# Attention turns and output products in 32-column tiles; output weights waited for at first use

## The edit

The turns become ordinary products with the identity, each of 32 output rows in a 32-column tile, and no longer `transpose`. The turn of values multiplies only by the columns of the identity that are used (68 of 128). The turn of maxima covers 64 of 128 rows. The sums of four row tiles are padded with zeros to 32 columns each and are put below one another in a 128x128 tile; the output weights stand four times in a tile of zeros, so that an output product contracts over 128 rows, in four 32-column tiles. Both `wo` and `zs` are therefore cleared by GpSimd first, and `wo` takes 12 small loads in place of 3. The wait for `wo` moves from TensorE's entry to the output products.

```diff
@@ -104,3 +104,2 @@
 SUM_STEP = 5
-ZR = DH + 2
 QKD = 16 * 2 * len(TERMS)
@@ -746,5 +745,5 @@
         z1 = sb("z1", [P, TT, DH])
-        zs = [sb(f"zs{v}", [P, KT, ZR]) for v in range(2)]
-        zT = sb("zT", [ZR, CH])
-        wo = sb("wo", [ZR, D])
+        zs = [sb(f"zs{v}", [P, KT, COLS]) for v in range(2)]
+        zT = sb("zT", [P, P])
+        wo = sb("wo", [P, TT, D])
         fs = [sb(f"fs{v}", [P, 2, D]) for v in range(2)]
@@ -758,3 +757,5 @@
         ones_landed = [shared["ones_landed0"]] + [sem(f"ones_landed{u}") for u in range(1, 3)]
+        wo_cleared = sem("wo_cleared")
         wo_loaded = sem("wo_loaded")
+        zs_cleared = sem("zs_cleared")
         pv_cleared = sem("pv_cleared")
@@ -816,5 +817,9 @@
                     put_ones(sp, shared["ones"], ks[u], ones_landed[u])
-                sp.dma_start(wo[0:DH], WO).then_inc(wo_loaded, 16)
-                sp.dma_start(wo[DH:DH + 1], bO.rearrange("(a n) -> a n", a=1)).then_inc(wo_loaded, 16)
-                sp.dma_start(wo[DH + 1:DH + 2], b2.rearrange("(a n) -> a n", a=1)).then_inc(wo_loaded, 16)
+                sp.wait_ge(wo_cleared, 1)
+                for t in range(TT):
+
+                    r = COLS * t
+                    sp.dma_start(wo[r:r + DH, t], WO).then_inc(wo_loaded, 16)
+                    sp.dma_start(wo[r + DH:r + DH + 1, t], bO.rearrange("(a n) -> a n", a=1)).then_inc(wo_loaded, 16)
+                    sp.dma_start(wo[r + DH + 1:r + DH + 2, t], b2.rearrange("(a n) -> a n", a=1)).then_inc(wo_loaded, 16)
                 for v in range(2):
@@ -888,2 +893,6 @@
 
+                nc.gpsimd.memset(wo[:], 0.0).then_inc(wo_cleared, 1)
+                for v in range(2):
+                    nc.gpsimd.memset(zs[v][:], 0.0).then_inc(zs_cleared, 1)
+                pool.wait_ge(zs_cleared, 2)
                 for v in range(2):
@@ -923,4 +932,3 @@
                         act.wait_ge(z_added, g - 1)
-                    z = sc[i % 3][:].rearrange("p (t h w) -> p t h w", t=TT, h=GH)
-                    nc.scalar.activation(zw[g % 2][:], z[:, :, :, 0:VW], ACT.Copy).then_inc(sc_done, 1)
+                    nc.scalar.activation(zw[g % 2][:].rearrange("p t h w -> p (t h w)"), sc[i % 3][:, 0:TT * GH * VW], ACT.Copy).then_inc(sc_done, 1)
 
@@ -936,3 +944,3 @@
                     act.wait_ge(sc_ready, i + 1)
-                    nc.scalar.activation(zT[:], sc[i % 3][0:ZR], ACT.Copy).then_inc(sc_done, 1)
+                    nc.scalar.activation(zT[:], sc[i % 3][:, 0:P], ACT.Copy).then_inc(sc_done, 1)
 
@@ -953,2 +961,4 @@
             def _(pe):
+                used = ident[:].rearrange("p (h w) -> p h w", h=GH)[:, :, 0:VW]
+
                 def score_bank(job):
@@ -1006,3 +1016,5 @@
                     pe.wait_ge(negm_ready, 2 * n + w + 1)
-                    pe.transpose(to[:, 0:P], negm[:], ident[:]).then_inc(sc_ready, 1)
+                    for r in range(0, GH * KT, COLS):
+                        ins = pe.matmul(to[r:r + COLS, 0:P], negm[:, r:r + COLS], ident[:], start=True, stop=True)
+                    ins.then_inc(sc_ready, 1)
 
@@ -1013,3 +1025,6 @@
                     for t in range(TT):
-                        ins = pe.transpose(to[:, t * P:(t + 1) * P], zt[g % 2][:, t * P:(t + 1) * P], ident[:])
+                        for r in range(0, P, COLS):
+
+                            ins = pe.matmul(to[r:r + COLS, GH * VW * t:GH * VW * (t + 1)], zt[g % 2][:, t * P + r:t * P + r + COLS], used,
+                                            start=True, stop=True)
                     ins.then_inc(sc_ready, 1)
@@ -1021,3 +1036,3 @@
                     for t in range(TT):
-                        ins = pe.transpose(to[0:ZR, t * P:(t + 1) * P], zs[b % 2][:, TT * c + t], ident[:])
+                        ins = pe.matmul(to[COLS * t:COLS * (t + 1), 0:P], zs[b % 2][:, TT * c + t], ident[:], start=True, stop=True)
                     ins.then_inc(sc_ready, 1)
@@ -1027,5 +1042,6 @@
                     pe.wait_ge(sc_done, SC["sum", m] + 1)
+                    pe.wait_ge(wo_loaded, 16 * 3 * TT)
                     for t in range(2):
-                        at = P * (2 * half + t)
-                        ins = pe.matmul(to[:, D * t:D * (t + 1)], zT[:, at:at + P], wo[:], start=True, stop=True)
+                        for r in range(0, P, COLS):
+                            ins = pe.matmul(to[r:r + COLS, D * t:D * (t + 1)], zT[:, r:r + COLS], wo[:, 2 * half + t], start=True, stop=True)
                     ins.then_inc(sc_ready, 1)
@@ -1035,3 +1051,2 @@
                 pe.wait_ge(zs_set, 4)
-                pe.wait_ge(wo_loaded, 16 * 3)
                 for _, _, jobs in ORDER:
```

## What the kernel has to compute

```python
xn = layernorm(x)                                   # (x - m) / sqrt(v + 1e-5)
Q, K, V = heads(xn @ WQ + bQ), heads(xn @ WK + bK), heads(xn @ WV + bV)
scores = where(causal, Q @ K.T / sqrt(16), -1e5)    # per batch and head, 2048 x 2048
Z = softmax(scores) @ V                             # b h s 16
attn = einsum('bhsd,de->bse', Z, WO) + 16 * bO      # summed over heads h
W1b, W2b = W1 + scale * m1(xn), W2 + scale * m2(xn) # m1, m2 from tokens 1..16 of each batch
out = x + attn + gelu(xn @ W1b.T + b1) @ W2b.T + b2
```

## Baseline

| what | before |
|---|---|
| time, median of 3 runs | 2353.41 us |
| profiled execution: its own time | 2355.62 us |
| profiled execution: span | 2353.8 us |
| granted TensorE clock, share of full speed | 0.986 |
| PE (TensorE matmul) busy | 2233.9 us, 95% |
| DVE (VectorE) busy | 1605.3 us, 68% |
| ACT (ScalarE) busy | 1576.5 us, 67% |
| POOL (GpSimd) busy | 474.7 us, 20% |
| 256 turns of values (line 1014), median of one | 273 ns |
| 31 turns of maxima (line 1007), median of one | 329 ns |
| 64 turns of sums (line 1022), median of one | 273 ns |
| 128 records of output products (line 1030), median of one | 374 ns |

### One profiled run, no edit

The page is one execution under the profiler, slowest core; times in us unless marked ns, Lnnn a source line. Parts: engine busy times, 40 slices in busy tenths (PEclk is TensorE's granted clock), DMA queues, the critical chain, the costliest instruction groups (busy, mean ns, idle before and its releaser), DMA issues.

```text
span 2353.8 us, 75860 instructions
## 1 busy us (share of the span) xinstructions
PE 2233.9 (95%) x33120; PEld 1212.4 (52%) x33120; DVE 1605.3 (68%) x3223; ACT 1576.5 (67%) x3102; POOL 474.7 (20%) x1070
## 2 busy tenths in 40 slices
PE   5999999999985999999999999999999999999998
PEld 3565656565542455454545545455454545545443
DVE  6233333241544988888898888888888888888850
ACT  2334343433114788888888888888888888888887
POOL 2101111111001121221213222131222213223132
PEclk9999999999997999999999999999999999999998
DMA  5343464232114112111212222122221212211011
GB/s 185 119 132 113 128 132 145 95 101 67 55 39 84 34 41 45 39 44 35 63 36 61 54 43 63 34 63 50 47 53 44 63 35 62 53 43 45 3 58 37
DMA packets 99808, 155.46 MB, mean 66 GB/s; under 512 B 13122, under 2 KB 79828, under 8 KB 99476
## 3 DMA queue, kind: packets, MB, share of 16 engines
q1 hardware_dynamic: 96788, 149.68, 24.3%
q10 hardware_dynamic: 2688, 0.92, 0.2%
HBM read 98.72 MB, written 51.71 MB: 64 GB/s over the span
## 4 chain that ended last, share of the span: by engine, by line
PE 57%; DVE 9%; issue 2%; ACT 1%; DMA 1%; SPq 0%; POOL 0%; POOLq 0%; ACTq 0%
PE ring L188 18%; PE sc L971 18%; PE pv L999 17%; DVE ring L201 6%; DVE mx L199 2%; PE sc L1014 2%; PE sc L1030 1%; ACT pr L910 1%; DVE mx L201 1%; DMA wo<-in_b 1%; PE sc L1022 0%; SPq L213 0%; DVE negm L1056 0%; PE sc L1007 0%; SPq L234 0%
## 5 line engine op out<-in xcount | busy, mean ns | idle before, releaser
L910 ACT ACTIVATE pr<-sc 128x512 f32<-128x512 f32 (+3 forms) x2560 | 1282.9, 535 | 229.8 <-PE sc L971 176.1
L201 DVE CUSTOM_DVE_ANT_0 ring<-ring,mask 128x640 f32<-128x640 f32 (+2 forms) x976 | 864.5, 913 | 103.0 <-PE ring L188 92.2
L971 PE MATMUL sc<-qs,ks 99*32 99x512 bf16 (+3 forms) x10240 | 880.8, 349 | 35.3 <-DMA wo<-in_b 30.9
L188 PE MATMUL ring<-ks,qs 96*32 96x512 bf16 (+3 forms) x10576 | 673.5, 336 | 31.3 <-DVE mx L201 25.7
L999 PE MATMUL pv<-pr,vq 128*17 128x256 f32 (+1 forms) x9216 | 671.3, 367 | 6.2 <-issue 4.5
L199 DVE TENSOR_REDUCE mx<-ring 128x1 f32<-128x768 f32 (+3 forms) x496 | 475.3, 958 | 126.1 <-PE ring L188 122.6
L971 PEld LDWEIGHTS sc<-qs,ks 99*32 99x32 bf16 x10240 | 272.9, 95 | 316.4 <-issue 52.9
L188 PEld LDWEIGHTS ring<-ks,qs 96*32 96x32 bf16 x10576 | 251.8, 96 | 321.7 <-DVE mx L201 111.2
L847 POOL TENSOR_SCALAR_AFFINE_SELECT pr<-pr 128x256 f32<-128x256 f32 x512 | 205.0, 406 | 871.9 <-ACT pr L910 869.7
L999 PEld LDWEIGHTS pv<-pr,vq 128*17 128x17 f32 x9216 | 246.5, 98 | 151.5 <-issue 20.2
L573 PE MATMUL psH<-xnT,eff 128*128 128x512 f32 x512 | 232.4, 603 | 8.7 <-ACT g L499 8.7
(11 more groups left out here) (77 smaller groups left out, 1077.0 us busy)
## 6 DMA issues: line engine op xcount, KB each, us to landing
qk_scr<-parts SPq DMA_DIRECT2D x64, 384.0 KB, 3.2
qs<-qk_scr SPq DMA_DIRECT2D x96, 256.0 KB, 4.1
ks<-qk_scr SPq DMA_DIRECT2D x96, 256.0 KB, 4.1
v_scr<-vp SPq DMA_DIRECT2D x64, 136.0 KB, 2.8
vq<-v_scr SPq DMA_DIRECT2D x16, 544.0 KB, 3.7
x_in<-in_x SPq DMA_DIRECT2D x16, 512.0 KB, 3.9
y<-in_x SPq DMA_DIRECT2D x16, 512.0 KB, 4.4
y_scr<-y SPq DMA_DIRECT2D x16, 512.0 KB, 2.9
```

The source lines that it names most:

```text
L188: ins = pe.matmul(pair[r:r + COLS, at + k1:at + k1 + w], q[0:KROWS, h, t * P + r:t * P + r + COLS], k[0:KROWS, h, k0 + k1:k0 + k1 + w], st ...
L201: ins = nc.vector.tensor_tensor_reduce(out=piece, in0=piece, in1=mask[:, MW - keys:MW], scale=1.0, scalar=NEG, op0=ALU.add, op1=ALU.max, a ...
L910: nc.scalar.activation(pr[h // 2][probs(n, s)][:, h % 2, q0:], sc[i % 3][:, q0:], ACT.Exp).then_inc(sc_done, 1)
L971: ins = pe.matmul(to[r:r + COLS, q0:], k[:, h, j * P + r:j * P + r + COLS], q[:, h, c * CH + q0:(c + 1) * CH], start=True, stop=True)
```

## Forecast, written ahead of the run

TensorE was taken to bound the attention. From 2353 us, 26 for the entry and 13 for the tiles came off, giving 2314 us, with 2297 to 2334 us for 8 in 10.

## Timing with the edit

New time over old: 0.9832, so faster.

The changed kernel took 2310.95 us (median of 4 runs, 2310.03 to 2319.46) against 2352.1 us of the kernel before in the same session (2348.85 to 2356.43): a ratio of 0.9832, 95% interval 0.9803 to 0.9861, or 41 us.

A forecast was written before the change was run, and what follows sets the result against it.

The forecast's parts named there:

- 26 us at the entry: Entry into attention: without the wait for wo, scores start near 705.5 in place of 731.65, about 26 us earlier.
- 13 us for the tiles: Turns and half outputs in 32-column tiles: 13 us counted of 32 at best, the score banks holding back part.
- the first quad's maxima and values would be there: Entry: first maxima land at about the clears' time; values, first in the queue, should be there two steps behind.
- low at the restart either way: Entry: TensorE's clock is low when it restarts, with or without the wait; no size given.
- 32 us at best: Tiles: 0.15 us from 64 turns of values, 0.25 from 32 half outputs, 0.3 from 47 turns of sums and maxima.
- The other side: Narrow tiles: weight loads cost 0.25 us a set, 64 turns take 2 us each, giving 2410 us; slower 0.03.

## Afterwards

### Why the prediction came out right

The forecast was 2314 us in a range of 2297 to 2334, from 26 us at the entry and 13 us for the tiles; measured were 2310.95, 41 us less than before. The main cause is both parts together, and neither part alone makes the sum: with the wait for the output weights moved alone the kernel took 2333.31 us (21.2 less than before), with the narrow tiles alone 2328.24 us (26.2 less). Between the profiled runs the start of the scores came 27.1 us earlier, 10.8 us of that were lost again in the first steps, and the rest of the attention took 24.8 us less: 41.1 us. The sum came out right by luck, because two errors in it cancelled: it left out the 10.8 us lost behind the entry, and it put the tiles at 13 of the 24.8 us that they gave.

**The entry: right in mechanism and size.** The step was that TensorE, ready once `pv` and `zs` were set, idled for a load that stood last in the queue and that nothing needed for 400 us more. The start of `attend` to the first scores fell from 29.4 to 2.3 us, 27.1 us. That the queue made the wait, and not the loads, is shown by a run that kept the wait and only issued those three loads first: the first scores came 2.7 us after the start, and the kernel took 2338.86 us, 15.6 less.

**What the earlier start runs into: missed.** The prediction asked whether the first quad's maxima and values would be there, and named nothing else to wait for. But the 4 MB of loads that TensorE had idled through now run beside its first products. 8.1 us after the first scores TensorE, and soon every engine, stood for 2.76 us; the transfers' share was 1.04 there, and one packet of instructions moved in it. Behind that the granted clock was 0.50 for 6 us. As the burst ended, TensorE stood again, for 3.62 us, and the clock was 0.50 for another 3 us. Until the third turn of values the changed kernel takes 84.85 us against 74.04 before, so 10.8 of the 27.1 us are given back. With the second quad's loads issued one per step, stops of 0.69 and 1.70 us are left of the two, the same stretch takes 76.59 us, and the kernel took 2303.26 us. That the burst of loads makes the stops is shown by this, and by first stops of 3.54, 7.10 and 3.12 us in the three other kernels that start amid the burst (each with a shorter one behind it), while the two that start behind the burst have no stop with that release of over 0.3 us there. That TensorE's instructions are what came late is inferred: the release is "issue" (nothing that the profile shows), and in all eight stops of over 1 us TensorE started again 2.3 to 3.4 us after a packet of instructions had ended. No run tested it by itself. The Trainium skill's page "Runtime: NRT & Kernel Launch", section "Instruction fetch mechanics", says that an engine's instructions come in 16 KiB blocks by a DMA queue of its own and that the cost is mostly hidden. The packet, listed at 0.02 MB, agrees with the size; if the inference is right, the cost is not hidden beside a full load of transfers, by the stops of these runs.

**The clock "low at the restart either way": right.** The granted clock was 0.50 in the first microseconds after the first scores in both kernels. It isn't so each time: with the wait moved alone it was 1.00 from 699 to 715 us. The further low stretch behind the stop wasn't foreseen.

**The tiles: prices right, the deduction wrong.** Products in 32-column tiles were priced by their columns: a turn of values was forecast at 0.46 us and takes 0.47, half an output at 0.86 and takes 0.86. The step that failed is the cut from "32 us at best" to 13 for the score banks that ScalarE must empty. From the third turn of values to the end the time fell from 1548.1 to 1523.3 us, 24.8 us, and there TensorE's waits for ScalarE to empty scores rose only from 3.2 to 3.8 us, with 0.6 us of new waits for the emptying of outputs: about 1 us held back, as far as the profile's waits show, where 19 had been counted. Where nothing but a turn of values lies between two turns, the interval fell from 30.37 to 30.14 us: the 0.12 us inside the turn and the 0.11 ahead of it arrive whole, 14.7 us over 64 turns, where 10 had been counted at best. The four intervals of a quad add up to 98.64 us before and 97.57 after in the early quads, which have no sums, and to 101.09 and 99.50 in the others: of the 1.07 us in the first the turns of values make 0.92, which leaves 0.15 for two turns of maxima, and a turn of sums and two half outputs add 0.5 us a quad, both less than forecast (0.3 us a turn of maxima, and 0.8 us a quad). So "32 us at best" was too high by its small jobs, and the turns of values were put too low.

**What pays in the turns of values** is the columns left out. With the same 32-column tiles over all 128 columns of the identity a turn took 0.87 us in place of 0.47, the third turn to the end 1547.4 us, and the kernel 2340.71 us: the whole gain of that stretch is gone, since such a turn, with 0.11 us less ahead of it, costs 0.17 us more than the full-width one of 0.59 us, 11 us over 64 turns, about what the other jobs save (24.8 less 14.7). As an ordinary product such a turn shows two records a product, where a `transpose` showed one, so that with all its columns it has more to do than before. Half an output has two records a product and 256 columns on both sides, and fell from 1.05 to 0.86 us with no column left out. The change of shape itself shows in the 0.11 us ahead of each turn: 0.54 us from the start of the last eight value products to a full-width turn, 0.43 to 0.44 to a narrow one, and 0.54 against 0.44 us to half an output that follows value products. The Trainium skill's page "TensorEngine Tiling (Array Packing)", section "Key Properties", says that changing the tiling mode drains TensorE. The trace agrees, with that 0.11 us as the price here; but a full-width turn's weights also start to load only with the turn (1152.32 us), and a narrow one's 0.21 us ahead of it (1127.11), so a load that isn't hidden may be part of it.

**The other side**, narrow weight loads so slow that a turn takes 2 us and the kernel 2410, did not come: the loads hide behind products of 68 columns.

**The first block** is not the change's: it ended 4.7 us earlier in the profiled run of the changed kernel, with the granted clock at 1.00 in 675 to 700 us against 0.86; its code is the same.

### What to carry to other kernels

A wait at an engine's entry for something needed much later costs as long as the queue ahead of it is; move the wait to the first use, and then ask what the engine will run into when it starts in the middle of the transfers it used to sit out. Here spreading a burst of 3 MB over the steps cut stops of 6.4 us to 2.4 and gave back 8 of the 10.8 us that the early start had lost. A small job between narrow-tile products pays for its columns and for the change of shape: the turn of values, written as an ordinary product in the narrow tiles, won only because it also leaves out columns that nobody reads, while half an output, an ordinary product on both sides, won with all of its columns.

### What the runs showed of the hardware

- A burst of loads from one queue, at 160 to 195 GB/s and a share of 1.0 of the 16 engines, stopped TensorE for 2.76, 3.12, 3.54 and 7.10 us in four kernels, each time with "issue" as the release and one packet of the queue listed as q8 instruction in the stretch (7.10 us: at 126 to 130 GB/s). A second stop of 3.62, 1.87, 0.68 and 1.90 us followed in the same four as the burst ended or just behind it; with the loads spread out, 0.69 and 1.70 us were left.
- Four side-by-side float32 products of 32 output rows cost by their columns down to 68: eight such sets take 0.47 us, and with 128 columns 0.87 us, 0.86 and 0.85 ns per column and set; weight loads of 128 x 32 float32 for each product do not show. Two passes are in this: each product shows as two records.
- The same burst of loads moved 134 to 139 GB/s in one profiled run and 160 to 221 in another, and what stood behind it in the queue landed 6 us later (24.1 against 18.0 us from issue). Nothing in these runs says why.
